# Masking the blocks left of the diagonal: from a TensorE product to an in-place GpSimd addition

## The edit

`bits` of row q are added by GpSimd to the c blocks left of the diagonal, in place in `leaky`, once VectorE has read the columns before (`masked_ready`). TensorE then only transposes the blocks. A slot of `bits` is released by that addition and no longer by TensorE. The bf16 identity is gone.

```diff
@@ -105,7 +105,6 @@
             return ctx.enter_context(nc.semaphore(name))
 
         ident = sb("ident", [P, P])
-        ident_bits = sb("ident_bits", [P, P], BF16)
         ones = sb("ones", [P, P])
         a_cols = sb("a_cols", [P, DC, R])
         w_col = sb("w_col", [T, 1])
@@ -190,7 +189,7 @@
         params_loaded = sem("params_loaded")
         ident_zero = sem("ident_zero")
         ident_ready = sem("ident_ready")
-        ident_bits_ready = sem("ident_bits_ready")
+        row_masked = sem("row_masked")
         setup_step = sem("setup_step")
         angles_ready = sem("angles_ready")
         cosines_ready = sem("cosines_ready")
@@ -371,15 +370,24 @@
             pool.wait_ge(ident_zero, 1)
             pool.affine_select(out=ident[:], in_=ident[:], compare_op=ALU.not_equal, fill=1.0, base=0,
                                pattern=[[-1, P]], channel_multiplier=1).then_inc(ident_ready, 1)
-            pool.wait_ge(ident_ready, 1)
-            pool.tensor_scalar(ident_bits[:], ident[:], 1.0, 1.0, ALU.mult, ALU.mult).then_inc(ident_bits_ready, 1)
 
             def convert(j, loop):
 
                 until_all(pool, loop, (adj_loaded[j % ADJ_SLOTS], 16 * (j // ADJ_SLOTS + 1), 16 * PAIR // ADJ_SLOTS),
                           (mask_turned[(j - BITS_SLOTS) % MASK_SLOTS], 16 * ((j - BITS_SLOTS) // MASK_SLOTS + 1), 16 * PAIR // MASK_SLOTS),
-                          (sT_ready, (j - BITS_SLOTS) // TILES * (TILES - 1) + (j - BITS_SLOTS) % TILES, 2 * (TILES - 1)))
+                          (row_masked, (j - BITS_SLOTS) // TILES * (TILES - 1) + (j - BITS_SLOTS) % TILES, 2 * (TILES - 1)))
                 pool.tensor_scalar(bits[:, j % BITS_SLOTS, :], adj_rows[:, j % ADJ_SLOTS, :], -1.0, MASKED, ALU.add, ALU.mult).then_inc(bits_ready, 1)
+
+            def mask_row(q, loop):
+
+                c, half = q % TILES, q // TILES % 2
+                if c == 0:
+                    return
+                until_all(pool, loop, (group_stored, (q // TILES + 1) * GROUPS, 2 * GROUPS), (masked_ready, q, PAIR),
+                          (bits_ready, q + 1, PAIR))
+                row = blocks_of_row(half, c, 0, c)
+                pool.tensor_tensor(row, row, bits[:, q % BITS_SLOTS, 0:c * P].rearrange("p (a j) -> p a j", j=P),
+                                   ALU.add).then_inc(row_masked, 1)
 
             def split_x(g, loop):
                 half, c = g // TILES % 2, g % TILES
@@ -397,6 +405,8 @@
                                    ALU.mult, ALU.add).then_inc(applied, 1)
 
             def step(q, loop):
+                if present(q + 2, loop):
+                    mask_row(q + 2, loop)
                 if present(q + CONVERTED, loop):
                     convert(q + CONVERTED, loop)
                 if present(q + SPLIT, loop):
@@ -776,18 +786,15 @@
         @block.tensor
         def _(pe):
             pe.wait_ge(ident_ready, 1)
-            pe.wait_ge(ident_bits_ready, 1)
 
             def transpose_scores(q, loop):
                 c, half = q % TILES, q // TILES % 2
                 if c == 0:
                     return
-                until(pe, group_stored, (q // TILES + 1) * GROUPS, loop, 2 * GROUPS)
+                until(pe, row_masked, q // TILES * (TILES - 1) + c, loop, 2 * (TILES - 1))
                 until(pe, probs_ready, q, loop, PAIR)
-                until(pe, bits_ready, q + 1, loop, PAIR)
                 for a in range(c):
-                    pe.matmul(ps_sT[:, a, :], block_at(half, c, a), ident[:], is_transpose=True, start=True, stop=False)
-                    last = pe.matmul(ps_sT[:, a, :], bits[:, q % BITS_SLOTS, a * P:(a + 1) * P], ident_bits[:], start=False, stop=True)
+                    last = pe.transpose(ps_sT[:, a, :], block_at(half, c, a), ident[:])
                 last.then_inc(sT_ready, 1)
 
             def multiply_scores(s, loop):
```

## The computation

```python
e = leaky_relu(einsum('bid,bjd,d->bij', x, x, a_rel[0]) + c, 0.2)
alpha = softmax(where(adj == 1, e, -9e15), axis=-1)
out = layernorm(x + einsum('bij,bjd->bid', alpha, x))
```

## Baseline

| | us |
|---|---|
| median of 3 runs | 755.88 (755.17 to 757.77) |
| the profiled execution, its own time | 754.28 |
| its span in the profile | 752.4 |
| TensorE busy | 703.6 (94%) |
| VectorE busy | 655.1 (87%) |
| ScalarE busy | 468.5 (62%) |
| GpSimd busy | 441.5 (59%) |
| GpSimd idle before `bits` (L382), waiting for TensorE's `ps_sT` (L790) | 182.3 |
| VectorE `pT_lo` (L572), 128 times | 168.3, mean 1.315 |
| VectorE `probs` from `leaky` and `maskT` (L567), 128 times | 107.8, mean 0.842 |
| chain that ended last | PE 42%, DVE 33%, issue 16%, POOL 3% |

### Profiler output for the unedited kernel

The page is one execution under the profiler, slowest core; times in us unless marked ns, Lnnn a source line. Parts: engine busy times, 40 slices in busy tenths (PEclk is TensorE's granted clock), DMA queues, the critical chain, the costliest instruction groups (busy, mean ns, idle before and its releaser), DMA issues.

```text
span 752.4 us, 18322 instructions
## 1 busy us (share of the span) xinstructions
PE 703.6 (94%) x5396; PEld 670.8 (89%) x5396; DVE 655.1 (87%) x1717; ACT 468.5 (62%) x761; POOL 441.5 (59%) x514
## 2 busy tenths in 40 slices
PE   3789999999999999899998999989998999999793
PEld 3679999999989999899998999989998999999793
DVE  2588999999979999799997999889997999999785
ACT  3577666767566676566665676666665567566461
POOL 1445558476654846558583674836657385666940
PEclk9999999999999999999999999999999999999998
DMA  2795748669584765748566495755848457474612
GB/s 70 230 257 153 205 147 230 203 152 257 161 214 143 208 203 153 225 161 227 183 189 180 161 244 171 228 148 155 251 146 256 142 178 230 145 234 138 179 45 79
DMA packets 149755, 136.98 MB, mean 182 GB/s; under 512 B 84160, under 2 KB 133312, under 8 KB 149696
## 3 DMA queue, kind: packets, MB, share of 16 engines
q1 hardware_dynamic: 147968, 136.35, 61.9%
q10 hardware_dynamic: 1728, 0.01, 0.1%
HBM read 100.67 MB, written 16.78 MB: 156 GB/s over the span
## 4 chain that ended last, share of the span: by engine, by line
PE 42%; DVE 33%; issue 16%; POOL 3%; DVEq 2%; ACT 2%; DMA 1%; POOLq 0%; ACTq 0%; SPq 0%
PE ps_o L824 22%; PE ps_scores L804 14%; DVE pT_lo L572 9%; DVE probs L567 6%; DVE ax_lo L581 4%; DVE stats L619 3%; PE ps_sT L789 3%; DVE leaky L594 3%; DVE y L614 2%; PE ps_x L814 2%; PE ps_sT L790 1%; DVE newton L521 1%; POOL y L396 1%; DVEq L284 1%; DVE xT_lo L578 1%
## 5 line engine op out<-in xcount | busy, mean ns | idle before, releaser
L824 PE MATMUL ps_o<-x_hi,pT_hi 128*128 128x258 f32 x1024 | 301.0, 294 | 4.1 <-POOL x_lo L390 4.1
L824 PE MATMUL ps_o<-x_hi,pT_lo 128*128 128x258 f32 x1024 | 291.7, 285 | 0.0
L824 PE MATMUL ps_o<-x_lo,pT_hi 128*128 128x258 f32 x1024 | 290.9, 284 | 0.0
L382 POOL TENSOR_SCALAR bits<-adj_rows 128x1024 bf16<-128x1024 int32 x128 | 140.1, 1095 | 215.8 <-PE ps_sT L790 182.3
L457 ACT ACTIVATE leaky<-ps_scores,steep_c 128x256 f32<-128x256 f32 (+2 forms) x192 | 111.5, 581 | 243.1 <-PE ps_scores L804 243.0
L824 PEld LDWEIGHTS ps_o<-x_hi,pT_hi 128*128 128x128 f32 x1024 | 196.2, 192 | 5.9 <-POOL x_lo L390 4.3
L824 PEld LDWEIGHTS ps_o<-x_lo,pT_hi 128*128 128x128 f32 x1024 | 196.5, 192 | 0.6
L824 PEld LDWEIGHTS ps_o<-x_hi,pT_lo 128*128 128x128 f32 x1024 | 195.4, 191 | 0.0
L572 DVE TENSOR_TENSOR pT_lo<-probs,pT_hi 128x1024 fp32r<-128x1024 f32 x128 | 168.3, 1315 | 2.2 <-ACT pT_hi L429 1.7
L804 PE MATMUL ps_scores<-xT_hi,ax_hi 128*128 128x384 f32 (+2 forms) x384 | 136.3, 355 | 21.6 <-DVE maxes L594 18.0
L429 ACT ACTIVATE pT_hi<-probs 128x1024 fp32r<-128x1024 f32 x128 | 134.6, 1051 | 19.9 <-PE ps_o L824 19.9
(11 more groups left out here) (69 smaller groups left out, 902.1 us busy)
## 6 DMA issues: line engine op xcount, KB each, us to landing
adj_rows<-in_adj_dram SPq DMA_DIRECT2D x128, 512.0 KB, 3.8
x_prep<-in_x_dram SPq DMA_DIRECT2D x64, 256.0 KB, 2.9
x_rows<-in_x_dram SPq DMA_DIRECT2D x64, 256.0 KB, 2.9
out_dram<-y SPq DMA_DIRECT2D x30, 512.0 KB, 3.9
maskT<-bits SPq DMA_TRANSPOSE x128, 2.8
out_dram<-y SPq DMA_DIRECT2D x1, 768.0 KB, 3.7
out_dram<-y SPq DMA_DIRECT2D x1, 256.0 KB, 3.6
a_cols<-in_L_gnn_a_rel_dram ACTq DMA_DIRECT2D x2, 2.5 KB, 3.5
```

Source lines behind the costliest of these rows:

```text
L382: pool.tensor_scalar(bits[:, j % BITS_SLOTS, :], adj_rows[:, j % ADJ_SLOTS, :], -1.0, MASKED, ALU.add, ALU.mult).then_inc(bits_ready, 1)
L824: last = pe.matmul(ps_o[:, q % 2, 0:DS], left[:, q % 2, a, :], right[:, half, a, :], start=(a == 0 and m == 0), stop=(a == TILES - 1 and m ...
```

## On the chip

Run time went up by 4.7%.

The changed kernel takes 790.68 us (789.53 to 792.85, 4 runs) against 755.52 us for the kernel before on the same chip: a ratio of 1.0466, 95% interval 1.043 to 1.0502. The time was forecast at 783 us, within 748 to 820 us.

What follows compares the result with a forecast made beforehand. The prediction took TensorE (94% busy) and VectorE (87%) as almost equally tight, with GpSimd and VectorE excluding one another. +54 us for their collisions less 27 us saved on TensorE gave +27 us, 783 us, range 748 to 820.

Steps and rivals of the forecast that it cites:

- Exclusion of the two engines: GpSimd and VectorE seem to exclude one another: x_lo subtraction 1.61 us instead of 0.64, pT_lo 1.79 instead of 1.22.
- two stretched instructions: GpSimd's x_lo subtraction beside a VectorE addition of two SBUF operands, and VectorE's pT_lo started inside a GpSimd conversion.
- Which VectorE instructions pay: GpSimd's row 7 mask, 2.2 us alone, can hold pT_lo or the column mask, both on the chain that ended last.
- the prediction's argument for the other outcome: mask_row starts just as the column mask ends, so it runs while VectorE reads PSUM and nothing collides.
- case for a faster kernel, 735 us: Nothing collides and TensorE keeps most of its saving: 735 us; chance of faster by over 0.3%: 0.2.
- The sum of the two engines' work: VectorE's two groups, 276 us, and GpSimd's 441.5 make 717 of 752 us; 143 more makes 860, which no longer fits.
- Half of the 108 us: Of the 108 us by which 860 exceeds the span, half is charged, the rest being double counting: +54 us.
- The price of the addition: GpSimd receives 57,344 elements per partition of f32 additions at 2.5 ns each: at least 143 us more.
- 27 us saved on TensorE: 448 bf16 products removed at 0.06 us each: at most 27 us, all on the busiest engine.
- x_lo late: GpSimd falls behind in the three steps where it applies the norm, so x_lo of the next batch comes late.

## Afterwards

### Why the prediction was right in direction and size, and which step failed

**The main cause.** The change made the kernel 35 us slower, most of it because GpSimd's longer and earlier instructions hold up small VectorE instructions that work in SBUF alone, and VectorE sets most of the pace. VectorE's busy time grew by 37.0 us, the span by 37.2 us, and VectorE's idle time by 0.2 us. Of the 37 us, 32 are in the normaliser, the check of the inverses and the spread maximum, which work on 1 to 128 elements per partition. With one operand of nearly all of these moved to PSUM and the work of the other engines as it was, the kernel fell from 790.7 to 753.3 us; the same edit took the kernel before from 757.7 to 746.2 us. So with these instructions out of the way the change costs 7.0 us instead of 35, and they account for about 28 of the 35. With GpSimd's addition cut to one element and all waits kept, the time was 737.6 us. The remaining 7 us are not shown by a run; in the traces TensorE waits 14 us longer for x_lo with the small instructions out of the way, and by an estimate loses about 10 us more to a lower granted clock, mostly behind these waits.

**Exclusion of the two engines: right.** The prediction read from two stretched instructions that GpSimd and VectorE exclude one another when both need SBUF. The trace after shows it sharply: an integer shift of 8 elements took 0.72 us and ended 0.02 us after GpSimd's addition of 640; the next instruction took 0.97 us and ended 0.02 us after GpSimd's conversion. With operands in PSUM the same pair took 0.15 and 0.17 us in the midst of the same addition. The Trainium skill, "SBUF — State Buffer", section "Who interferes with whom", says that a VectorE instruction in a two-port mode (which it lists for `tensor_scalar`), or with two SBUF inputs beside a GpSimd instruction that reads SBUF, and the GpSimd instruction block each other for a whole instruction, and that with at most one SBUF input and outside those modes VectorE doesn't contend. The trace agrees with both halves.

**Which VectorE instructions pay: wrong. This is the step that failed.** The prediction put the cost on pT_lo and the column mask, the two large additions on the chain. They grew by 4.6 and 0.3 us in total. GpSimd's addition is released by the end of the column mask, and VectorE then spends a few microseconds on instructions that read PSUM. The large additions are mostly clear of it, just as the prediction's argument for the other outcome had said. But in three of the eight steps of a batch, small instructions on SBUF stand in exactly that stretch, and several of them wait for the end of a GpSimd instruction. An integer shift of 8 elements went from 0.15 to 0.72 us on average, the multiply-add behind it from 0.17 to 0.98, and the spread maximum from 0.56 to 1.03. The prediction's case for a faster kernel, 735 us, failed for the same reason: it took all that VectorE does in that stretch for work on PSUM.

**The sum of the two engines' work: right number, wrong meaning.** By the prediction GpSimd's busy time and VectorE's two large groups were to come to 860 us and not fit beside each other; they came to 566.3 + 172.9 + 108.1 = 847 us. Yet GpSimd was idle for 175.9 us before its addition, so the pair was not full. Half of the 108 us by which 860 exceeds the span before, 54 us, was charged without a row for the half. That it lies near the 53 us between the changed kernel and the one with the one-element addition is luck and no support for the way it was derived. The 783 us came out near 790.7 in part by luck too: 54 us were put on the wrong instructions, and 27 us taken off for TensorE work that was worth about 3.

**The price of the addition: close.** For GpSimd's addition at least 143 us was said, from 2.5 ns per element of a subtraction of 256; measured were 132.9 us, with 1.91 us for the 896 elements of a batch's row 7 instead of 2.2. Part of the time of the short subtraction was a fixed cost: the addition takes 0.43 us for 128 elements and 1.91 for 896, so 1.92 ns per element more and 0.18 us fixed. The Trainium skill, "GPSIMD Engine Reference", section "Instruction dispatch", puts GpSimd's two-input floor at about 2.5 cycles per element. By the 1.2 GHz of the same page's section "Specifications" that is an estimate of 1.87 us for 896 elements. The trace's 1.91 us lies near it, but the 1.92 ns that each further element takes here is less than the 2.08 ns of this estimate.

**27 us saved on TensorE: right in size, wrong in worth.** The prediction took 27 us off for the removed products. TensorE's busy time, which counts overlapping matmuls once, fell by 17 us. With a second product of zeros put back TensorE was busy 25 us longer and the kernel took 793.7 us, so the work was worth about 3 us, and the subtraction of 27 us from the forecast was not justified. Where VectorE is relieved, the time does fall below that of the kernel before, as the 737.6 us with the one-element addition show, but the share of TensorE's saving in that was not measured apart.

**x_lo late: right.** The prediction said that GpSimd falls behind in the three steps where it applies the norm, and that x_lo of the next batch comes late. In such steps it stood back to back for 25 us, from 445.16 to 470.20 us of the trace, and it has 13% of the chain that ended last against 3% before. TensorE waited 16.4 us for x_lo against 4.1 us.

### What to carry to other kernels

Before work is moved to GpSimd, list every VectorE instruction that falls beside it and has two tensor inputs in SBUF, or is a `tensor_scalar` from SBUF to SBUF, by count and not by size: an instruction of 8 elements can wait for the end of a GpSimd instruction of 1 to 2 us. Batch-norm statistics and a reduction from SBUF to SBUF, beside the same additions, were not held (0.42 and 0.15 us). Where VectorE is the bound, give such small instructions one operand in PSUM; that took 11 us off the kernel before and 37 us off the changed one. Masking with a TensorE product and these operands in PSUM, 746.2 us, is the fastest of these kernels that computes the layer. A busy time that grows while the instructions stay the same can be a wait in disguise, and the groups by form show in which instructions.

### What the runs showed of the hardware

- A VectorE instruction that has waited out one GpSimd instruction doesn't put its successor first. GpSimd's conversion started at 432.35 us, before the successor at 432.44 us, and the successor waited again, for 0.97 us instead of 0.17.
- VectorE instructions of up to 9 elements with a PSUM operand were as quick as undisturbed ones in SBUF (0.15 to 0.18 us), so the move cost them nothing here.
- Taking the small instructions out of the way lengthened others: in the changed kernel pT_lo took 1.383 us on average with the operands in PSUM against 1.351 without, the column mask 115.0 us in all against 108.1, and the median subtraction for x_lo on GpSimd 1.48 us against 0.74.
- In that kernel, seven of TensorE's eleven waits of 1.8 to 2.1 us between 100 and 695 us were followed by a stretch at the lower level of the granted clock, with products 0.21 us apart instead of 0.12. Each such stretch cost about 1.7 us, nearly as much as the wait before it.
